# Moving the scan steps of a head from the gate projection's slots to the output projection's slots

## The edit

Steps 1, 2 and 3 of each head move from slots 2, 3 and 4 to slots 4, 5 and 6. The last step of head 0 moves from slot 6 to slot 7. Step 0 (decay exponentials, end weights) stays in slot 1, and the last step of head 1 stays in `tail`. No instruction is added or removed.

```diff
@@ -368,8 +368,8 @@
         SCAT = G * NH * 16
         ZROWS = N
 
-        STEP_AT = {1: 0, 2: 1, 3: 2, 4: 3}
-        LAST_STEP, LAST_SLOT = 4, 6
+        STEP_AT = {1: 0, 4: 1, 5: 2, 6: 3}
+        LAST_STEP, LAST_SLOT = 4, 7
 
         def run(eng, prologue, front, mix, tail, fin):
 
```

## The computation

```python
# x: (8, 512, 32, 32) float32, N = 1024 tokens per batch item, 2 heads of 256 channels, 8 states
xz = silu(in_w @ gn(x) + in_b); x_ssm, res, gate = split(xz, 3)
xf = silu(depthwise_conv3(x_ssm) + dw_b)
x_h = permute_tokens_per_head(xf)
dt, B, C = dbc_w @ xf + dbc_b            # dt through softplus; permuted as x_h
h_t = exp(dt_t * A) * h_(t-1) + dt_t * B_t * x_t          # selective scan
y_t = sum_over_states(h_t * C_t) + D * x_t                # then permuted back
y = y * silu(gate) + res
x = x + silu(out_w @ y + out_b)
x = x + last_w @ gn(x) + last_b
```

## Where the time went without the edit

| what | value |
|---|---|
| median of 3 runs | 1558.07 us |
| profiled execution: time, span | 1557.13 us, 1555.3 us |
| mean granted clock of TensorE | 0.913 |
| PE busy | 1249.6 us (80%) |
| DVE busy | 819.7 us (53%) |
| ACT busy | 712.5 us (46%) |
| L667 output projection, two instructions to a matmul, 512 of them | 229.5 us busy |
| L619 PE, idle before it, for DVE link_t L1233 | 39.5 us in 16 waits |
| L667 PE, idle before it, for DVE u L1265 | 3.4 us in 2 waits |
| L868 ACT residual eviction, mean of one | 774 ns |
| L1265 and L1273 DVE additions, mean of one | 693 and 692 ns |
| L1275 and L1041 DVE statistics, mean of one (two L1041 to a tile) | 695 and 676 ns |
| stretch 800.50 to 809.00 us (slot 1, half 0) | PE busy 6.63 of 8.50 us, granted clock 1.00 |

### Profiler output for the unedited kernel

How to read it: one execution, slowest core, us unless ns; L and a number is a source line. 1 busy time by engine, 2 the same in 40 slices (tenths; PEclk the granted TensorE clock), 3 DMA queues, 4 the chain that set the end, 5 groups by cost and what they waited for, 6 DMA issues and landing times. The chain is left out here.

```text
span 1555.3 us, 15999 instructions
## 1 busy us (share of the span) xinstructions
PE 1249.6 (80%) x5389; PEld 630.3 (41%) x5389; DVE 819.7 (53%) x1209; ACT 712.5 (46%) x974; POOL 426.5 (27%) x524
## 2 busy tenths in 40 slices
PE   0645454899989998898899898899889968988986
PEld 0222231454435453445345453545345433543442
DVE  4864572736465556555464656555564525354222
ACT  3333442633772465544572375345563445334223
POOL 0032147110822065202612073204610262104200
PEclk9877676999999999999999999999999988998997
DMA  6205207210643037200742037201711073104001
GB/s 212 82 27 172 54 27 253 64 45 1 205 156 82 1 114 246 54 27 15 250 112 63 0 128 231 54 27 61 246 45 38 14 252 76 48 0 162 28 1 55
DMA packets 83169, 144.81 MB, mean 93 GB/s; under 512 B 25504, under 2 KB 58288, under 8 KB 80944
## 3 DMA queue, kind: packets, MB, share of 16 engines
q1 hardware_dynamic: 69392, 109.45, 22.5%
q0 software_dynamic: 12288, 34.68, 6.8%
q10 hardware_dynamic: 1440, 0.05, 0.1%
HBM read 92.18 MB, written 51.98 MB: 93 GB/s over the span
## 5 line engine op out<-in xcount | busy, mean ns | idle before, releaser
L667 PE MATMUL c_ps<-u,out_w 128*128 128x512 f32 x512 | 229.5, 605 | 3.4 <-DVE u L1265 3.4
L531 PE MATMUL c_ps<-xn,in_w 128*128 128x512 f16 x512 | 200.5, 392 | 38.4 <-ACT gt L860 27.1
L532 PE MATMUL c_ps<-xn,in_w 128*128 128x512 f16 x512 | 200.7, 392 | 0.0
L533 PE MATMUL c_ps<-xn,in_w 128*128 128x512 f16 x512 | 200.4, 391 | 0.0
L531 PE MATMUL a_ps<-decay,in_w 128*128 128x512 f16 x256 | 107.4, 420 | 79.8 <-ACT rows_sb L796 69.6
L879 ACT ACTIVATE rt<-c_ps,out_b 128x512 f32<-128x512 f32 x64 | 44.0, 687 | 235.2 <-PE c_ps L667 235.2
L1436 POOL DMA_INDIRECT rows<-rows_sb,idx_a x128 | 139.3, 1088 | 36.9 <-issue 30.5
L667 PEld LDWEIGHTS c_ps<-u,out_w 128*128 128x128 f32 x512 | 99.6, 196 | 122.1 <-issue 114.9
L1377 POOL DMA_INDIRECT yg<-y_rows,idx_c x128 | 127.2, 994 | 38.1 <-issue 37.0
L1273 DVE TENSOR_TENSOR x<-x,rt 128x512 f32<-128x512 f32 x64 | 44.3, 692 | 172.7 <-ACT rt L879 172.7
L1351 POOL TENSOR_TENSOR rs<-gv,cst 128x4 f32<-128x4 f32 (+1 forms) x11 | 14.7, 1333 | 390.3 <-DVE gv L1072 379.2
(11 more groups left out here) (186 smaller groups left out, 2272.4 us busy)
## 6 DMA issues: line engine op xcount, KB each, us to landing
xp<-rows SPq DMA_DIRECT2D x16, 1092.0 KB, 7.9
xa<-in_x SPq DMA_DIRECT2D x8, 2048.0 KB, 10.2
rows_sb<-c_rows SPq DMA_DIRECT2D x64, 256.0 KB, 4.5
y_rows<-xp SPq DMA_DIRECT2D x16, 1024.0 KB, 4.6
x<-in_x SPq DMA_DIRECT2D x32, 512.0 KB, 4.7
out<-x SPq DMA_DIRECT2D x32, 512.0 KB, 3.3
xn<-in_in_w SPq DMA_DIRECT2D x1, 2048.0 KB, 7.9
rows<-rows_sb,idx_a POOLq DMA_INDIRECT x128, 2.6
```

Of the source, the lines that this page charges most:

```text
L531: nc.tensor.matmul(out, w[:, 0, kt, cols], hi[kt], start=kt == 0, stop=False)
L532: nc.tensor.matmul(out, w[:, 0, kt, cols], lo[kt], start=False, stop=False)
L533: mm = nc.tensor.matmul(out, w[:, 1, kt, cols], hi[kt], start=False, stop=kt == KT - 1)
L667: mm = nc.tensor.matmul(c_ps[c_bank(use)][:, :], out_w[:, kt, m * P:(m + 1) * P], u[:, kt, :], start=kt == 0, stop=kt == KT - 1)
```

## Timing with the edit

The changed kernel takes 1636.45 us (median of 4 runs, 1634.79 to 1639.11) beside 1558.88 us for the kernel before. By these medians it is 78 us slower. Either way the kernel is slower, clear of the noise. The forecast of 1614 us had the sign and most of the amount, but its range ended at 1630 us.

What follows compares the result with a forecast made beforehand. TensorE was taken as the bound, so only waits count: 9 halves at +3.8 us and 5 with statistics at +5.1 make 60 us, less a little for absorbed pauses, giving 1614 us, between 1594 and 1630.

Steps and rivals of the forecast that it cites:

- The length of VectorE's chain: Per half, VectorE needs 6.1 us for step 1, 1.4 for slot 4's addition and statistics, 5.5 for step 2: 13.0 us.
- The wait for the link factors in slot 6: TensorE, with about 8.2 us of work against links after 13.0 us, waits about 4.8 us in slot 6.
- The wait for `u` before slot 4: Before slot 4 the last residual eviction (0.77 us) and addition to `u` (0.69 us) remain, about 1.9 us with handoffs.
- The wait of the kernel before: Before step 3's link product TensorE idles 2.88 us for VectorE's link factors; new waits of 6.7 us replace 2.9 per half.
- The clock's drop moves from slot 4 to slot 6 and costs the same: TensorE's clock, at 0.75 for 6.70 us after the link wait, loses about 1.7 us, now in slot 6, same cost.
- About 4 us off for pauses that later waits absorb: Over the whole kernel, a little is taken off the 60 us for pauses absorbed by later waits, giving 1614 us.

## Afterwards

### Why the prediction was right in sign and too low

The scan's steps 1, 2 and 3 were moved from slots 2, 3 and 4 of each half of 512 tokens to slots 4, 5 and 6, where the output projection of `u` stands. The main cause of the 78 us is the length of what VectorE does between the start of the output projection and the link factors. Its steps 1 and 2, with the addition and statistics of slot 4 between them, take 12.9 us and now start only when the last `u` is written, which is also when TensorE starts the output projection. TensorE has only 8.5 us of work before the link product, which needs the last result of that chain, and so it waits 4.3 to 5.6 us in each of the 14 halves of trips that have both a scan and an output projection. With one output tile more (3.43 us) ahead of the link product, and VectorE's order unchanged, the kernel took 1555.27 us against 1636.45. With step 1 (the two multiplications, 6.1 us) put back into slot 2 and step 2 (5.5 us) one slot earlier, ahead of slot 4's addition, it took 1525.24 us.

Both steps have a part in it. With most of the second multiplication left out, the waits for the links fell only from 66.7 to 48.2 us (kernel 1603.26 us), as slot 4's addition, which stands ahead of step 2, then waited 0.45 to 0.70 us for its output tile in every half. An estimate from these rows: step 1 back with step 2 left in slot 5 would keep the 48.2 us, and both steps in slot 4 without the addition between them would take 6.1 + 5.5 = 11.6 us, still 3.1 more than TensorE's 8.5. Neither was run.

- **The length of VectorE's chain, forecast 13.0 us: right.** From the start of the multiplications to the end of the link factors the changed kernel shows 12.87 us (853.75 to 866.62 us). TensorE's work beside it, forecast 8.2 us, is 8.50 us.
- **The wait for the link factors in slot 6, forecast 4.8 us, and 6.1 where the next item's statistics stand in the chain: right within half a microsecond.** Measured were 4.3 to 4.4 us and 5.4 to 5.6 us, 66.7 us over the 14 halves.
- **The wait for `u` before slot 4, forecast to remain with 1.9 us: right.** It is 1.7 us, and the clock stayed at 1.00 over the next 4 us behind all 14 of these waits.
- **The wait of the kernel before, taken as 2.9 us in every half: wrong.** Its 14 waits sum to 28.7 us, 2.05 on average. In half 1 five of seven were 0.73 to 1.07 us, as in the rows below. There the clock had fallen in slot 1; TensorE's matmuls took longer, VectorE went on at its own pace, and the later wait shrank. The profile's table had it: 39.5 us in 16 waits, at most 2.5 on average. The error of 12 us (14 times 2.9 is 40.6) was hidden, by luck, by another: the new waits were forecast at 100 us (9 times 6.7 and 5 times 8.0), and 90.5 us were measured (66.7 for the links and 23.8 for `u`). The net came out at 61.8 us, beside 60.
- **"The clock's drop moves from slot 4 to slot 6 and costs the same": the step that failed.** It was forecast as nothing and measured as 18.3 us of longer matmuls, most of the 22 us by which the result left the forecast. The premise of one drop in every half before the change was wrong. Behind the link wait the clock fell in 7 of the 14 halves before (granted clock 0.57 to 0.64 over the next 4 us, and 1.00 in the other seven, five of them with waits of 0.73 to 1.07 us and two with 2.44 us). After the change it fell in all 14, and in six of them it stayed low for longer. Over the 8 us behind each link wait the granted clock of the 14 halves gives 11.5 us lost before and 29.4 after (8 us times what is missing to 1.00). A shorter drop lost 1.5 to 1.7 us, the six longer ones 2.5 to 3.0 us. Seven more drops are thus some 11 us of the difference, the greater length of six some 7 us. The drops in slot 1 add nothing: five of 14 pauses there were followed by one in either kernel.
- **About 4 us off for pauses that later waits absorb: right in kind.** Waits and clock sum to 80.1 us, and the span grew by 77.7.

The 8 us behind a link wait (columns us, busy time of PE, PEld, DVE, ACT and POOL, PEclk, DMA share, GB/s): two halves of the kernel before, without a drop and with one, then two of the changed kernel, with a shorter and a longer one.

```profile
1163.29:1171.29 8.00, 8.00 (x22) 4.08 (x23) 2.63 (x4) 1.28 (x2) 3.94 (x5) 1.00 0.31 89
822.30:830.30 8.00, 8.00 (x18) 4.07 (x19) 1.47 (x3) 1.28 (x2) 3.95 (x5) 0.79 0.28 85
```

```profile
866.86:874.86 8.00, 8.00 (x22) 5.34 (x23) 1.81 (x4) 1.29 (x2) 0.00 (x0) 0.81 0.00 0
925.72:933.72 8.00, 8.00 (x16) 4.46 (x17) 2.23 (x4) 0.84 (x2) 0.00 (x0) 0.65 0.00 0
```

This is the kernel before in half 1 of a trip, first the waits of TensorE and then the clock by stretch, with the same columns:

```profile
1030.78 0.39 PE L531 MATMUL c_ps<-xn,in_w 128*128 128x512 f16 x1 [1.96 <-ACT gt L860]
1046.31 0.67 PE L619 MATMUL b_ps<-s_sb,link_t 128*128 128x256 f32 x2 [1.07 <-DVE link_t L1233]
```

```profile
1031.00:1035.00 4.00, 4.00 (x12) 1.55 (x11) 3.40 (x4) 1.05 (x2) 0.00 (x0) 0.58 0.00 0
...
1046.30:1052.00 5.70, 5.69 (x17) 3.07 (x18) 1.03 (x2) 1.28 (x2) 0.00 (x0) 1.00 0.00 0
```

The stretch at 0.58 cost 1.7 us of matmuls but was mostly given back at the link wait, which was 1.07 instead of 2.7 us as in a trip whose slot 1 had kept its clock. Behind the short wait the clock stayed at 1.00. In the changed kernel VectorE's chain starts only after slot 3, so a drop in slot 1 delays both engines alike and nothing is given back: the link wait of half 1 was 5.61 us in a trip with such a drop and 5.62 us in one without.

Two things were not in the forecast and came out of the runs. The link product had filled TensorE's wait for `u`: with VectorE's steps in slots 2 and 3 and only the link product and head 0's output late, the kernel took 1593.61 us, 38 us more than before, with 51.0 us of waiting for `u`. And the state sums can fill the same wait: with step 1 in slot 2 and step 2 at slot 4, it shrank to 0.4 us. Whether the move loses or gains thus depended on where VectorE's steps stand: with all of them moved the kernel loses 78 us, and with step 1 left in slot 2 and step 2 put at slot 4, ahead of that slot's addition, it gains 1.9% (ratio 0.9811).

PE busy does not grow in proportion to the waits for links and `u`. It goes more nearly with the number of drops. The drops are counted behind the pause in slot 1 and behind the wait for links or `u` of the 14 halves:

| kernel | waits, us | drops in slot 1, behind the waits | PE busy, us |
|---|---|---|---|
| step 1 in slot 2, step 2 in slot 4 | 4.6 | 5, 0 | 1237.5 |
| link product one slot later | 43.4 | 1, 1 | 1240.3 |
| before | 28.7 | 5, 7 | 1249.6 |
| one multiplication cut short | 72.0 | 7, 6 | 1258.0 |
| both of VectorE's steps back | 47.6 | 5, 12 | 1262.3 |
| after the change | 90.5 | 5, 14 | 1267.9 |

The first two rows stand the other way round, by 2.8 us, and in the last two rows some of the drops are longer. The two kernels with 43.4 and 47.6 us differ in how the waiting is divided. One has waits of 1.7 us for `u` and 0.9 to 2.3 us for the links, the other single waits of 2.1 to 4.5 us. Why one pause is followed by the low level and another of the same length is not stays open.

### What to carry to other kernels

Before moving a chain of one engine into the slots of another, add up what stands in each queue from the point where both start to the point where they meet: here 12.9 us on VectorE (14.0 with the next item's statistics in the chain) against 8.5 us on TensorE, in each of 14 halves. Look also for an instruction in the middle of the chain that waits for the other engine, as slot 4's addition does for its output tile: shortening what stands ahead of it soon gains nothing. Count the filler as well: a small independent product that stands in front of a wait is worth as much as the wait it covers, and taking it away is a cost of its own. Take the wait of before as the sum over all its instances from the table of waits, not from one half, and count the drops of the clock over all instances too, before and after, since here the kernel before had only 7 in 14 halves.

### What the runs showed of the hardware

The lowered clock was worth a quarter of the loss, 18.3 of 80.1 us, though TensorE's waits grew by 4.4 us a half. Pauses of nearly one length were followed by either level: 1.96 us of waiting by 0.58 over 4.00 us in one trip of the kernel before and by 1.00 in another (half 1, from 859.36 us on), 2.25 us by 1.00 over the next 3.90 us with the link product one slot later. Waits of 4.3 to 5.6 us were followed by the low level in all 14 halves of the changed kernel. So the price of a single pause cannot be read off its length here; the longest ones paid it in every case, and some paid more (7.30 us at 0.62 are 2.8 us lost, 6.70 us at 0.75 are 1.7).

The Trainium skill, page "TensorE: Matmul & The Clock Gate", section "What's actually happening", says that the gate has only two settings, half or full rate, and depends on how busy TensorE has recently been. The traces agree on the levels: the f16 matmuls of 512 columns start 0.215 us apart in stretches at 1.00, and the three of one weight tile take 1.28 us instead of 0.65 after the 1.96 us wait of half 1 in the changed kernel; a value such as 0.57 is a mean over both.
